# A GNN layer kernel: the source weight taken as a row maximum, and window sums that accumulate in place

## The chip, the cores and the metric

The kernel runs on one core of one Trainium2 chip. The metric is the device time of one execution in microseconds (us). Five engines work side by side and meet through semaphores: TensorE (PE, matrix products), VectorE (DVE), ScalarE (ACT), GpSimd (POOL), and SyncE (SP), which here does nothing but issue transfers (DMAs).

## The reference

Two layers run over one graph: 6250 nodes, 206,250 edges sorted by target, 128 features. In each layer of the first network a weight `ew` is computed for every edge, and then the graph convolution that the change touches:

```python
deg = jax.ops.segment_sum(ew, col, num_segments=N) + 1.0
dinv = jax.lax.rsqrt(deg)
norm = dinv[row] * ew * dinv[col]
agg = jax.ops.segment_sum(norm[:, None] * xw[row], col, num_segments=N)
```

So every edge needs `dinv` of its source node (a look-up in a table of 6250 values), times `ew`, times the source's feature row, summed over the edges of a target. A second network follows, with a plain sum over the neighbours; the change doesn't reach it.

## The kernel before

**Tiling.** The edges, padded, lie in 404 groups of 512 (`GE`), a group in 4 blocks (`SUB`) of 128 edges. Four groups (`U`) make a step, 101 steps (`STEPS`) a round. A group's targets lie in a window of at most 32 nodes (`SW`), so that a block's sum is a product of a 128x32 matrix of weighted one-hots with the block's 128x128 source rows. A bit later the window is added to the accumulator `acc` at the group's base.

**Stages.** A prologue prepares tables and indices; among its last steps it stores `srcp_d`, one bf16 number per edge that is the source's high part, `src // 98` (`HT` = 98). Then, for each of the two graph convolutions, an edge round makes `ew` and writes the gathered source rows to `kept_d` in DRAM (256 KB a group), `degrees` turns the sums of the weights into `dinv` and into `dinv_h`, a 64x98 table of it (in three bf16 pieces, `dinv_h3`), and `sum_kept_round` (L1258 to L1469) sums. `aggregate` calls the last two. `finish_second` ends the second layer; its `codes` on POOL prepare the second network. `reset_windows` clears the accumulators and, once, makes the cell numbers. All stages are closed by a barrier.

**One step of `sum_kept_round`.** All queues run two steps in the loop's body, with two buffers (`par`). What sets the order is the order in which each engine's queue was written, and the semaphores:

- SP, `load(it + 1)`: four source loads (L1289), each a row of 512 numbers from `srcp_d`, broadcast to 64 partitions; two groups (a pair, `q`) share the 128 partitions. They wait until ACT has read the buffer two steps earlier (`s_sq`). Then four loads from `kept_d` (L1295), each of which waits until the sums of the same group two steps earlier are done (`s_sum`).
- ACT: `stage_parts` of the step before (L1331, PSUM to SBUF, 128x512), `one_hots` of two steps ahead (for each pair a Square, L1321, of source part minus partition, and a Relu, L1325, of one minus that: 1 where they agree), and `stage_folded` (L1336). Each pair waits for its own two source loads.
- PE: `look(it + 1)` (L1366), 24 products for each pair of one-hots with `dinv_h3`, which lay for every edge the 98 entries of its source's table row into PSUM; then `sums(it)` (L1379), 16 products, four for each group, every one into a strip of its own; then `fold_windows` of the step before (L1388), four products that add the four strips of a group. Since one queue holds them, the sums can't start before the look-up of the next step has.
- DVE: `window_hits` (L1411), then `pick` (L1420), 16 times: of the 98 entries of an edge the one whose number equals the low part `srct`, by comparing, multiplying and adding up along the row; `weigh` (L1428) and `hot_of` (L1434), which makes the weighted one-hots that the sums of the step wait for.
- POOL: four additions into `acc` (L1459).

## Time and profile before

| | |
|---|---|
| median of three timed runs | 6701.0 us |
| lowest, highest | 6698.0, 6709.38 us |
| span of the profiled execution | 6714.1 us |
| busy: PE, DVE, POOL, ACT | 74%, 59%, 53%, 39% of the span |
| first sums of the two summing rounds | at 2458.4 and 5384.1 us |
| last ones | at 3055.8 and 5975.6 us |

The span is that of one profiled execution, which took a little longer than the timed ones. Busy shares are means over stages that differ: DVE is busy for 59% of the span, but for more in the summing rounds. Issuing a DMA is not counted as busy; SP's rows give the time from the first issue of a row to the end of the last. A row of the windows view has the window, its length, the busy time of PE, of its weight load, DVE, ACT and POOL with the number of instructions (of a single line, only of the engines that it uses), the granted TensorE clock as a share of full speed, the busy share of the DMA engines and GB/s. A row of the source view has the number of instructions, the shortest, median and longest in ns, and the first and last start; under it stands what the engine sat idle for (us, times). A row of a timeline has start, duration, engine, line, operation, output and inputs, number, and in brackets the idle time before it and what ended that. PSUM and SBUF tiles carry the names of the buffers they were cut from, so `pieces`, `counts`, `pt`, `pu`, `pz` and `pd` stand for several tiles each; the line tells which.

### The profile page before, as it was taken

The page shows a single profiled execution, that of the slowest core. Times are in us where ns is not written, and L with a number is a line of the kernel's source. Part 1 is how long each engine was busy: PE and PEld are TensorE (multiplying, and loading weights), DVE is VectorE, ACT ScalarE, POOL GpSimd, SP SyncE. Part 2 cuts the span into 40 slices and gives each one's busy share as a digit, 9 for nine tenths or more (in the row PEclk, how much of TensorE's full clock was granted, in tenths as well). Part 3 has the DMA queues.
Part 4 walks back from the last instruction along what each step waited for, and adds up shares of the span by engine and source line. Part 5 has one row for each costly group of instructions (what it writes and reads, how often), then busy time and mean ns, then how long its engine had stood idle before and what let it go on. Part 6 is the DMA issues. An engine that isn't in the chain of part 4 may idle for free. (4 is left out here: it accounts for less than half of the span.)

```text
span 6714.1 us, 158802 instructions
## 1 busy us (share of the span) xinstructions
PE 4993.9 (74%) x41016; PEld 3317.3 (49%) x41016; DVE 3976.5 (59%) x16487; ACT 2624.4 (39%) x4173; POOL 3591.2 (53%) x4285
## 2 busy tenths in 40 slices
PE   2565566565566658885999999999999577767996
PEld 1222222222222236764666666666666366656885
DVE  4666666666666668885555545555554488883113
ACT  2444444444444435554333333334333255543001
POOL 2777777777777711112777777777777311141000
PEclk6777777777777767676999999999999767768998
DMA  4777777777777747774777777777777477743553
GB/s 110 199 204 199 201 201 199 199 201 201 199 203 200 201 126 220 221 219 123 222 221 219 219 217 220 221 219 221 220 219 220 116 212 220 223 132 138 183 183 124
DMA packets 1122380, 1308.17 MB, mean 195 GB/s; under 512 B 225167, under 2 KB 861175, under 8 KB 1121882
## 3 DMA queue, kind: packets, MB, share of 16 engines
q1 hardware_dynamic: 853994, 791.46, 39.1%
q0 software_dynamic: 155136, 423.83, 24.4%
q10 hardware_dynamic: 113184, 92.13, 5.1%
q8 instruction: 25, 0.41, 0.0%
q14 instruction: 41, 0.34, 0.0%
HBM read 972.33 MB, written 334.56 MB: 195 GB/s over the span
## 5 line engine op out<-in xcount | busy, mean ns | idle before, releaser
L816 POOL DMA_INDIRECT counts<-tab_p,idx x1616 | 1672.5, 1035 | 533.9 <-issue 492.8
L816 POOL DMA_INDIRECT counts<-tab_pr,idx x1616 | 1556.4, 963 | 534.3 <-issue 482.0
L1114 PE MATMUL pz<-tmpb,pieces 96*128 96x64 bf16 x1616 | 132.0, 212 | 965.8 <-DMA counts<-tab_p,idx 641.3
L1459 POOL TENSOR_TENSOR acc<-acc,pieces 128x32 f32 x808 | 200.4, 248 | 1117.9 <-ACT pieces L1336 1015.1
L929 DVE BATCH_NORM_STATS2 st<-pz 128x6 f32<-128x64 f32 x1616 | 252.8, 219 | 871.1 <-PE pz L1085 863.7
L1114 PEld LDWEIGHTS pz<-tmpb,pieces 96*128 96x128 bf16 x1616 | 87.6, 107 | 1203.5 <-issue 1203.0
L1084 PE MATMUL pz<-wz,pieces 96*128 96x65 f32 x3232 | 665.3, 289 | 0.8 <-ACT pieces L1205 0.8
L918 DVE TENSOR_SCALAR counts<-cell_ids,counts 128x950 bf16<-128x950 f16 x1616 | 650.8, 467 | 0.0
L1085 PE MATMUL pz<-wv,pieces 128*128 128x65 f32 x3232 | 644.9, 282 | 0.0
L1205 ACT ACTIVATE pieces<-pu,eub 128x512 f32<-128x512 f32 x404 | 277.8, 688 | 780.7 <-PE pu L1074 778.6
L1124 PE MATMUL pu<-counts,pieces 128*128 128x475 bf16 x1616 | 565.7, 517 | 10.0 <-DVE counts L918 9.9
L1084 PEld LDWEIGHTS pz<-wz,pieces 96*128 96x128 f32 x3232 | 507.2, 197 | 100.0 <-issue 97.7
L1495 PE MATMUL pz<-counts,pieces 128*128 128x247 f16 x4557 | 525.4, 277 | 13.3 <-DMA counts<-counts_d 13.3
L935 DVE TENSOR_TENSOR pieces<-counts,pz 128x256 f32<-128x256 f32 x404 | 170.0, 421 | 606.7 <-PE pz L1114 593.8
L1124 PE MATMUL pt<-counts,pieces 128*128 128x475 bf16 x1616 | 515.1, 480 | 2.1 <-DVE counts L918 2.0
L1085 PEld LDWEIGHTS pz<-wv,pieces 128*128 128x128 f32 x3232 | 510.2, 198 | 0.0
L1074 PE MATMUL pu<-pieces,tmpb 96*128 96x512 f32 x808 | 469.5, 664 | 43.1 <-ACT pieces L1202 41.8
L1495 PEld LDWEIGHTS pz<-counts,pieces 128*128 128x128 bf16 x4557 | 440.1, 97 | 98.5 <-DMA counts<-counts_d 13.4
L1321 ACT ACTIVATE pieces<-counts,neg_p 128x512 f32<-128x512 bf16 x404 | 291.8, 722 | 493.0 <-DMA counts<-srcp_d 474.5
L1420 DVE SCALAR_TENSOR_TENSOR pieces<-iota_t,srct,pt 128x98 f32<-128x98 f32 x1616 | 399.5, 314 | 96.3 <-PE pt L1366 95.3
L1420 DVE SCALAR_TENSOR_TENSOR pieces<-iota_t,srct,pu 128x98 f32<-128x98 f32 x1616 | 399.1, 313 | 0.2
L1102 PE MATMUL pd<-pieces,ones_col 128*1 128x128 f32 x1616 | 383.8, 392 | 4.3 <-DVE acc L995 4.3
(326 smaller groups left out, 8972.4 us busy)
## 6 DMA issues: line engine op xcount, KB each, us to landing
kept_d<-counts SPq DMA_DIRECT2D x808, 256.0 KB
counts<-kept_d SPq DMA_DIRECT2D x808, 256.0 KB
pieces<-rel_d SPq DMA_DIRECT2D x404, 192.0 KB
pieces<-rel_d ACTq DMA_DIRECT2D x404, 192.0 KB
counts<-counts_d SPq DMA_DIRECT2D x93, 698.2 KB, 7.4
counts<-srcp_d SPq DMA_DIRECT2D x808, 64.0 KB
counts_d<-tmpb SPq DMA_DIRECT2D x202, 232.8 KB
counts<-counts_d SPq DMA_DIRECT2D x31, 931.0 KB, 4.8
```

The lines of the kernel that those rows point to most:

```text
L816: pool.indirect_dma_start(out=rows[:, par, u, j, 0:width], out_offset=None, in_=table, in_offset=bass.IndirectOffsetOnAxis(ap=idx[:, 2 * h ...
L918: last = nc.vector.tensor_scalar(new_c[:, u % 2, j, :], cell_ids[:, :], ccol[:, ds(i * SUB + j, 1)], None, ALU.is_equal)
L929: nc.vector.bn_stats(st16[:, u * SUB + j, :], z[:, j, 0:ED])
L1074: nc.tensor.matmul(pu[u % 2][:, :], win[0:WE, par, u, :], tT[0:WE, u, :], start=False, stop=True, skip_group_check=True).then_inc(s_u, 1)
L1084: nc.tensor.matmul(o, tT[0:WE, u, j * P:(j + 1) * P], wz[0:WE, :], start=True, stop=False)
L1085: last = nc.tensor.matmul(o, uT[:, u % 2, j * P:(j + 1) * P], wv[:, :], start=False, stop=True)
L1102: last = nc.tensor.matmul(pd[0][0:1, 0:U * WIN], ones_col[:, :], by_tile(hotd)[:, j, :, :], start=(j == 0), stop=(j == SUB - 1))
L1124: last = nc.tensor.matmul(built[u % 2][:, h, 0:CHALF], new_p[:, u % 2, :, j], new_c[:, u % 2, j, h * CHALF:(h + 1) * CHALF], start=(j == 0 ...
L1205: nc.scalar.activation(uT[:, u % 2, :], pu[u % 2][:, :], ACT.Relu, bias=eub1[:, 0:1]).then_inc(s_urelu, 1)
L1321: nc.scalar.activation(dist, srcp_row[:, slot, :], ACT.Square, bias=neg_p[:, 0:1]).then_inc(s_sq, 1)
L1420: last = nc.vector.scalar_tensor_tensor(junk[:, u * SUB + j, :], iota_t[:, :], srct[:, ds(i * SUB + j, 1)], looked[u][:, j * HT:(j + 1) * ...
L1495: last = nc.tensor.matmul(pz[par][:, 0:CN].rearrange("p (g w) -> p g w", w=CW), h3[:, m, t, :], counts[:, par, :, t * CW:(t + 1) * CW], st ...
```

## The change

The one-hot of a source changes its code. `HT` is 112, so that the high part `src // 112` has 56 values (`HI`) instead of 64, and 8 partitions of each half are free. They carry the 7 bits of the low part and a row of ones. The table that they are multiplied with, `code_tab`, holds 2 or -2 for each bit and column, and the row of ones an offset, so that the code adds 0 in the column that has the edge's low part, and -2 for each bit that differs in the others. The entry of an edge is then the maximum of its row of 112, and `pick` is one reduction for a group instead of four operations.

- In DRAM, `srcp_d` is replaced by `high_d` (bytes) and `bits_d` (8 rows of bytes per edge row). The prologue makes the bits on DVE (`mark_codes` makes the code table) and stores them, in rows 0 to 95 and 96 to 100 apart.
- A step loads the sources in four DMAs still, two broadcast to 56 partitions and two of 8 rows, now each for a half of both pairs; ACT waits for all four before the first pair. `kept_d` comes in two DMAs of two groups, which wait for all sums of two steps earlier.
- The sums of a group go into one strip of 32 rows and accumulate over its four blocks; `parts` is 128x128 instead of 128x512, and one transposition (`turn_sums`) replaces the four fold products.
- `reset_windows` and `codes` lose the operations that put `srct` together again.

On SP, in the last step but one of a round, the loads for the last step stand in this order before (`distance_squared` is `s_sq`, which ACT raises, `sum_done` is `s_sum`, which PE raises):

```order
L1289 DMA counts<-srcp_d 64x512 [waits distance_squared]
L1289 DMA counts<-srcp_d 64x512
L1289 DMA counts<-srcp_d 64x512 [waits distance_squared]
L1289 DMA counts<-srcp_d 64x512
L1295 DMA counts<-kept_d 128x512 [waits sum_done] x4
```

and afterwards so:

```order
L1328 DMA counts<-high_d 56x2x512 [waits distance_squared]
L1331 DMA counts<-bits_d 8x2x512
L1328 DMA counts<-high_d 56x2x512
L1331 DMA counts<-bits_d 8x2x512
L1335 DMA counts<-kept_d 128x2x512 [waits sum_done]
L1335 DMA counts<-kept_d 128x2x512
```

Two kept loads stand where four stood, behind one wait, and the four source loads stand ahead of them behind one wait instead of two.

On PE, in the same step, before (the second pair's look-up, the sums with a wait for each kept load `rows_in1_u`, then the fold; `hot_ready` is raised by DVE, `tile_staged` and `sums_staged` by ACT):

```order
L1366 MATMUL pu<-counts 128x98 [waits dinv_picked,source_one_hot_ready]
L1366 MATMUL pu<-counts 128x98 x23
L1379 MATMUL pz<-counts,pieces 32x128 [waits rows_in1_0,tile_staged,hot_ready]
L1379 MATMUL pz<-counts,pieces 32x128 x3
L1379 MATMUL pz<-counts,pieces 32x128 [waits rows_in1_1]
L1379 MATMUL pz<-counts,pieces 32x128 x3
L1379 MATMUL pz<-counts,pieces 32x128 [waits rows_in1_2]
L1379 MATMUL pz<-counts,pieces 32x128 x3
L1379 MATMUL pz<-counts,pieces 32x128 [waits rows_in1_3]
L1379 MATMUL pz<-counts,pieces 32x128 x3
L1388 MATMUL pd<-counts,pieces 128x32 [waits sums_staged,tile_staged]
L1388 MATMUL pd<-counts,pieces 128x32 x3
```

and afterwards:

```order
L1407 MATMUL pu<-counts 128x112 [waits dinv_picked,source_one_hot_ready]
L1407 MATMUL pu<-counts 128x112 x23
L1421 MATMUL pz<-counts,pieces 32x128 [waits rows_in1_0,rows_in1_1,tile_staged,hot_ready]
L1421 MATMUL pz<-counts,pieces 32x128 x15
L1431 MATMUL pd<-ident,pieces 128x128 [waits sums_staged,tile_staged]
```

The sixteen products stand in one row behind all their waits, and the last row is the transposition, a single product.

The diff, cut to its core:

```diff
...
-                sp.wait_ge(s_srcq, 7)
-                sp.dma_start(srcp_d.rearrange("(p e) -> p e", p=GP), gsrcp).then_inc(s_store, 16)
+                sp.wait_ge(s_code, 2)
+                sp.dma_start(code_d.rearrange("(o b) l -> o b l", o=1), code_row[:, :, 0:HT]).then_inc(s_span, 16)
+                sp.wait_ge(s_span, 32)
+                for h in range(2):
+                    sp.dma_start(code_tab[h * HP + HI:(h + 1) * HP, :], code_d).then_inc(s_store, 16)
+                sp.wait_ge(s_srcq, 7 + BITS)
+                m = GP // 16 * 16
+                for p0, p1 in ((0, m), (m, GP)):
+                    sp.dma_start(high_d.rearrange("(p e) -> p e", p=GP)[p0:p1, :], high8[p0:p1, :]).then_inc(s_store, 16)
+                    for k in range(2):
+                        sp.dma_start(bits_d[p0:p1, 4 * k:4 * k + 4, :], bits8[k][p0:p1, :, :]).then_inc(s_store, 16)
...
                 src_link = chain(dve, s_srcq)
+
+                def mark_codes():
+
+                    for b in range(BITS):
+                        last = nc.vector.memset(code_row[:, b, :], -FAR)
+                    last.then_inc(s_merge, 1)
+                    dve.wait_ge(s_merge, 1)
+                    for b in range(BITS):
+                        row = code_row[:, b, :].rearrange("o (a t s) -> o a t s", t=2, s=1 << b)
+                        last = nc.vector.memset(row[:, :, 1, :], FAR)
+                    last.then_inc(s_code, 1)
+                    dve.wait_ge(s_code, 1)
+                    all_bits = code_row[:, BITS, :]
+                    nc.vector.tensor_reduce(all_bits, code_row[:, 0:BITS, :].rearrange("o b l -> o l b"), axis=AXX,
+                                            op=ALU.add).then_inc(s_merge, 1)
+                    dve.wait_ge(s_merge, 2)
+                    nc.vector.tensor_scalar(all_bits, all_bits, BITS * FAR, -0.5, ALU.add, ALU.mult).then_inc(s_code, 1)
+
...
+                mark_codes()
+                nc.vector.memset(bits8[1][:, 3, :], 1)
+                for b in range(BITS):
+                    src_link(nc.vector.tensor_scalar(bits8[b // 4][:, b % 4, :], low8, b, 1,
+                                                     ALU.logical_shift_right, ALU.bitwise_and))
...
                     if cells:
-                        upper, cell = tmpb[:, :], rawz[:, :]
+                        near, cell = tmpb[:, :], rawz[:, :]
                         link = chain(dve, s_code)
                         nc.vector.tensor_copy(part_row, part_ids[:, :].unsqueeze(2).broadcast_to([P, P, SUB]))
-                        nc.vector.tensor_scalar(upper, srct[:, :], float(NT), None, ALU.is_ge)
+                        nc.vector.tensor_scalar(near, rel[:, :], float(CW - 1), None, ALU.is_le)
                         link(nc.vector.tensor_tensor(cell, idx_all, srct[:, :], ALU.subtract))
-                        link(nc.vector.scalar_tensor_tensor(pcol, cell, 1.0 / NT, upper, ALU.mult, ALU.add))
-                        link(nc.vector.scalar_tensor_tensor(cell, upper, -float(NT), srct[:, :], ALU.mult, ALU.add))
-                        link(nc.vector.scalar_tensor_tensor(cell, cell, float(CW), rel[:, :], ALU.mult, ALU.add))
-                        link(nc.vector.tensor_scalar(upper, rel[:, :], float(CW - 1), None, ALU.is_le))
-                        link(nc.vector.scalar_tensor_tensor(ccol, cell, 1.0, upper, ALU.add, ALU.mult))
+                        link(nc.vector.tensor_scalar(pcol, cell, 1.0 / NT, None, ALU.mult))
+                        link(nc.vector.scalar_tensor_tensor(cell, srct[:, :], float(CW), rel[:, :], ALU.mult, ALU.add))
+                        link(nc.vector.scalar_tensor_tensor(ccol, cell, 1.0, near, ALU.add, ALU.mult))
...
                 def _(sp):
                     def load(it, par):
+                        sp.wait_ge(s_sq, done((it - 2) * PAIRS + PAIRS - 1))
+                        for h in range(2):
+                            slots = srcp_row[h * HP:(h + 1) * HP, par * PAIRS:(par + 1) * PAIRS, :]
+                            sp.dma_start(slots[0:HI, :, :], high_d[ds(it * GROW, GROW)].rearrange(
+                                "(q h e) -> h q e", q=PAIRS, h=2)[h:h + 1, :, :].broadcast_to([HI, PAIRS, GE])
+                            ).then_inc(s_win[par][0], 16)
+                            sp.dma_start(slots[HI:HP, :, :], bits_d[ds(it, 1), :, :].rearrange(
+                                "o b (q h e) -> h (o b) q e", q=PAIRS, h=2)[h, :, :, :]).then_inc(s_win[par][0], 16)
+                        sp.wait_ge(s_sum, sums_to(it - 2))
                         for q in range(PAIRS):
-                            sp.wait_ge(s_sq, done(it * PAIRS + q - 2 * PAIRS))
-                            for h in range(2):
-                                sp.dma_start(srcp_row[h * HP:(h + 1) * HP, par * PAIRS + q, :],
-                                             srcp_d[ds((it * U + 2 * q + h) * GE, GE)].rearrange("(o e) -> o e", o=1)
-                                             .broadcast_to([HP, GE])).then_inc(s_win[par][q], 16)
-                        for u in range(U):
-                            i = it * U + u
-                            sp.wait_ge(s_sum, sums_to(i - 2 * U))
-                            sp.dma_start(rows_kept[:, par, u, :], kept_d[ds(i, 1), :, :].rearrange("o p f -> (o p) f")
-                                         ).then_inc(s_gat[par][u], 16)
+                            sp.dma_start(rows_kept[:, par, 2 * q:2 * q + 2, :],
+                                         kept_d[ds(it * U + 2 * q, 2), :, :].rearrange("g p f -> p g f")
+                                         ).then_inc(s_gat[par][q], 16)
...
                         for q in range(PAIRS):
                             n = it * PAIRS + q
                             slot = par * PAIRS + q
-                            act.wait_ge(s_win[par][q], 32 * (k + 1))
+                            act.wait_ge(s_win[par][0], 64 * (k + 1))
...
                     def stage_parts(it, par):
-                        act.wait_ge(s_sum, sums_to(it * U + U - 1))
+                        act.wait_ge(s_sum, sums_to(it))
                         act.wait_ge(s_fold, done(it - 2))
-                        nc.scalar.activation(parts[:, par, :], parts_bank[par][:, 0:U * D], ACT.Copy).then_inc(s_stage, 1)
+                        nc.scalar.activation(parts[:, par, :], parts_bank[par][:, 0:D], ACT.Copy).then_inc(s_stage, 1)
...
                         pe.wait_ge(s_hot, done(it))
                         pe.wait_ge(s_stage, done(it - 2))
-                        for u in range(U):
-                            pe.wait_ge(s_gat[par][u], 16 * (k + 1))
-                            for j in range(SUB):
-                                nc.tensor.matmul(parts_bank[par][j * SW:(j + 1) * SW, u * D:(u + 1) * D],
-                                                 hotw[:, par, :, u * SUB + j],
-                                                 rows_kept[:, par, u, j * D:(j + 1) * D],
-                                                 start=True, stop=True).then_inc(s_sum, 1)
-
-                    def fold_windows(it, par):
+                        for q in range(PAIRS):
+                            pe.wait_ge(s_gat[par][q], 16 * (k + 1))
+                        for j in range(SUB):
+                            for u in range(U):
+                                mm = nc.tensor.matmul(parts_bank[par][u * SW:(u + 1) * SW, 0:D],
+                                                      hotw[:, par, :, u * SUB + j],
+                                                      rows_kept[:, par, u, j * D:(j + 1) * D],
+                                                      start=(j == 0), stop=(j == SUB - 1))
+                                if j == SUB - 1:
+                                    mm.then_inc(s_sum, 1)
+
+                    def turn_sums(it, par):
                         pe.wait_ge(s_stage, done(it))
                         pe.wait_ge(s_staged, done(it - 2))
-                        for u in range(U):
-                            mm = nc.tensor.matmul(fold_bank[par][:, u * SW:(u + 1) * SW], parts[:, par, u * D:(u + 1) * D],
-                                                  fold, start=True, stop=True)
-                        mm.then_inc(s_fold, 1)
+                        nc.tensor.transpose(turned_bank[par][:, 0:U * SW], parts[:, par, :], ident[:, :]).then_inc(s_fold, 1)
 
...
                         i = it * U + u
                         dve.wait_ge(s_look, looked_to(it * U + u // 2 * 2 + 1))
                         dve.wait_ge(s_w, done(it - 1))
-                        for j in range(SUB):
-                            last = nc.vector.scalar_tensor_tensor(
-                                junk[:, u * SUB + j, :], iota_t[:, :], srct[:, ds(i * SUB + j, 1)],
-                                looked[u][:, j * HT:(j + 1) * HT], ALU.is_equal, ALU.mult,
-                                accum_out=wd[:, u * SUB + j:u * SUB + j + 1])
-                        last.then_inc(s_pick, 1)
+                        nc.vector.tensor_reduce(wd[:, u * SUB:(u + 1) * SUB],
+                                                looked[u][:, 0:SUB * HT].rearrange("p (j t) -> p j t", j=SUB),
+                                                axis=AXX, op=ALU.max).then_inc(s_pick, 1)
...
 
                     def codes():
                         link = chain(pool, s_code)
-                        pool.wait_ge(s_upper, 2)
+                        pool.wait_ge(s_upper, 1)
                         link(nc.gpsimd.tensor_scalar(ew[:, :], ew[:, :], 1.0 / NT, 0.25, ALU.mult, ALU.add))
                         link(nc.gpsimd.tensor_scalar(ew[:, :], ew[:, :], ROUND, ROUND, ALU.add, ALU.subtract))
-                        link(nc.gpsimd.tensor_tensor(ew[:, :], ew[:, :], code[:, :], ALU.add))
-                        link(nc.gpsimd.tensor_scalar(code[:, :], code[:, :], -float(NT * CW), 1.0, ALU.mult, ALU.add))
-                        link(nc.gpsimd.tensor_scalar(srct[:, :], srct[:, :], float(CW), None, ALU.mult))
-                        link(nc.gpsimd.tensor_tensor(srct[:, :], srct[:, :], code[:, :], ALU.add))
+                        link(nc.gpsimd.tensor_scalar(srct[:, :], srct[:, :], float(CW), 1.0, ALU.mult, ALU.add))
                     for c in range(NC):
...
                     nc.vector.tensor_tensor(ew[:, :], idx_all, srct[:, :], ALU.subtract).then_inc(s_upper, 1)
-                    nc.vector.tensor_scalar(code[:, :], srct[:, :], float(NT), None, ALU.is_ge).then_inc(s_upper, 1)
...
                     link(nc.vector.reciprocal(dinv[:, :], dinv[:, :]))
                     link(nc.vector.reciprocal(dinv_h, dinv_h))
-
+                    link(nc.vector.tensor_scalar(dinv_h, dinv_h, is_high[:, 0:1], None, ALU.mult))
                     link(nc.vector.tensor_copy(dinv_h3[:, 0, :], dinv_h))
                     link(nc.vector.tensor_tensor(rest_h[:, 0, :], dinv_h, dinv_h3[:, 0, :], ALU.subtract))
                     link(nc.vector.tensor_copy(dinv_h3[:, 1, :], rest_h[:, 0, :]))
                     link(nc.vector.tensor_tensor(rest_h[:, 1, :], rest_h[:, 0, :], dinv_h3[:, 1, :], ALU.subtract))
                     link(nc.vector.tensor_copy(dinv_h3[:, 2, :], rest_h[:, 1, :]))
+                    link(nc.vector.tensor_tensor(dinv_h3[:, 0, :], dinv_h3[:, 0, :], code_tab[:, :], ALU.add))
                     link(nc.vector.tensor_tensor(big, h_sb[:, :, :], bc_t(dinv), ALU.mult))
 
...
```

## Rows read from the trace of the kernel before

**Rows 1.** The page's first line: the profiled span.

```profile
span 6714.1 us, 158802 instructions
```

**Rows 2.** Busy time of 2500 to 2900: all, L1379 alone, L1420 alone.

```profile
2500.00:2900.00 400.00, 327.90 (x5896) 278.06 (x5896) 345.31 (x2347) 226.69 (x403) 66.39 (x268) 0.70 0.73 220
...
2500.00:2900.00 400.00, 116.06 (x2144) 85.27 (x2144) 0.70 0.73 220
...
2500.00:2900.00 400.00, 260.42 (x2144) 0.70 0.73 220
```

**Rows 3.** The sums' line (L1379) in round one, idle time before it, and round two.

```profile
L1379 PE MATMUL pz<-counts,pieces x3232: 272/417/445, 2458.4 to 3055.8; 128*32 128x128 f32 x191
...
  DVE pieces L1434: 0.2, 1
...
L1379 PE MATMUL pz<-counts,pieces x3232: 272/417/445, 5384.1 to 5975.6; 128*32 128x128 f32 x191
```

**Rows 4.** Waits, 2500 to 2900: us in total, times, longest.

```profile
ACT pieces L1321 <- DMA counts<-srcp_d: 148.4, 67, 3.1
...
PE pu L1366 <- ACT counts L1325: 34.1, 50, 0.9
```

**Rows 5.** Timeline, SP's queue: start, us, line, operation.

```profile
2646.33 2.18 SPq L1295 DMA_DIRECT2D counts<-kept_d  x4
2649.26 2.55 SPq L1289 DMA_DIRECT2D counts<-srcp_d  x4
2652.10 2.18 SPq L1295 DMA_DIRECT2D counts<-kept_d  x4
```

**Rows 6.** Timeline, ACT, first and fourth of one pass.

```profile
2652.85 0.72 ACT L1321 ACTIVATE pieces<-counts,neg_p 128x512 f32<-128x512 bf16 x1 [2.21 <-DMA counts<-srcp_d]
...
2655.27 0.63 ACT L1325 ACTIVATE counts<-pieces 128x512 bf16<-128x512 f32 x1
```

**Rows 7.** Timeline, PE, from sums to sums.

```profile
2645.39 1.95 PE L1379 MATMUL pz<-counts,pieces 128*32 128x128 f32 x32
...
2650.76 1.11 PE L1379 MATMUL pz<-counts,pieces 128*32 128x128 f32 x32
...
2656.03 1.16 PE L1366 MATMUL pu<-counts 64*128 64x98 bf16 x24 [0.40 <-ACT counts L1325]
...
2657.12 1.43 PE L1379 MATMUL pz<-counts,pieces 128*32 128x128 f32 x32
```

**Rows 8.** Timeline, SP and ACT at the start of either round.

```profile
2444.85 2.84 SPq L1289 DMA_DIRECT2D counts<-srcp_d  x4
...
2448.77 0.72 ACT L1321 ACTIVATE pieces<-counts,neg_p 128x512 f32<-128x512 bf16 x1 [3.95 <-DMA counts<-srcp_d]
...
5349.47 2.40 SPq L1289 DMA_DIRECT2D counts<-srcp_d  x4
...
5352.62 0.72 ACT L1321 ACTIVATE pieces<-counts,neg_p 128x512 f32<-128x512 bf16 x1 [3.18 <-DMA counts<-srcp_d]
```

**Rows 9.** Windows, 120 to 130: busy of five engines, clock, DMA share, GB/s.

```profile
120.00:130.00 10.00, 0.00 (x0) 0.00 (x0) 0.00 (x0) 0.00 (x0) 0.00 (x0) 0.50 0.06 26
```

**Rows 10.** Timeline, SP and DVE at the prologue's end.

```profile
112.63 0.29 SPq L490 DMA_DIRECT2D srcp_d<-tmpb  x1
...
133.51 0.18 DVE L755 COPY iota_row<-iota_row 128x32 f32<-128x32 f32 x1 [50.27 <-PEq L344]
```

**Rows 11.** Timeline, DVE, two passes of the reset of the windows.

```profile
147.15 1.84 DVE L772 SCALAR_TENSOR_TENSOR rawz<-tmpb,srct 128x1616 f32<-128x1616 f32 x1
...
150.90 1.00 DVE L774 TENSOR_SCALAR tmpb<-rel 128x1616 f32<-128x1616 f32 x1
```

**Rows 12.** Timeline, PE, last operation of the second round.

```profile
5978.67 1.91 PE L1388 MATMUL pd<-counts,pieces 128*128 128x32 f32 x8 [0.85 <-ACT pieces L1331]
```

**Rows 13.** Groups of instructions (count, busy us, mean ns): a reduction.

```profile
L944 DVE TENSOR_REDUCE zl<-pieces 128x4 f32<-128x256 f32 x404 | 169.7, 420 | 22.5
```

**Rows 14.** Timeline, POOL, before the second layer.

```profile
6029.21 3.60 POOL L1837 TENSOR_TENSOR ew<-ew,tmpb 128x1616 f32<-128x1616 f32 x1
```

99 lines of the change are left out of this document (53 added, 46 removed).

## The prediction

> **What bounds the kernel now.** The profiled execution spans 6714.1 us [rows 1], the median of the three timed runs is 6701.0; I work with differences and apply them to the median. The change's weight lies in `sum_kept_round`, which runs twice with 101 steps. Its sums start from 2458.4 to 3055.8 us and from 5384.1 to 5975.6 [rows 3]: 597.4 and 591.5 us over 100 steps each, 5.94 us a step, some 1190 us in all. So 0.1 us a step is 20 us.
>
> The first view to read there is the busy time of the engines in 400 us of the first round [rows 2]: VectorE (DVE) 345 us, 86%, more than any other. That makes the picks (L1420, 260.42 us over 67 steps, 3.9 us a step) look like the bound, and the change shortens just them. The second view says otherwise. Of the 101 sums of the first round, one waited for the hot weights that DVE makes (L1434), for 0.2 us [rows 3]. If DVE set the pace, PE would wait for it in nearly each step. PE waits instead for the one-hots of ScalarE (ACT) before the second look-up of a step, 50 times in 67 [rows 4], and ACT itself waits 148.4 us in all, in each of the 67 steps, for the `srcp_d` rows to land [rows 4].
>
> The third view, one pass in order of time, shows why those rows come late: a loop that runs over two steps. The sums that start at 2645.39 [rows 7] free a kept buffer. SP's kept loads wait for them and start at 2646.33, 0.94 later; four issues take 2.18 [rows 5]. Behind them in the same queue stand the source loads of the next step, from 2649.26 on, 0.75 us after the last kept issue. ACT has the first pair at 2652.85, 3.59 after their first issue, and ends its fourth operation at 2655.27 + 0.63 = 2655.90 [rows 6], 3.05 later. The look-up starts 0.13 later, at 2656.03, and the sums stand right behind it, at 2657.12 [rows 7], 1.09 later. The sum is 0.94 + 2.18 + 0.75 + 3.59 + 3.05 + 0.13 + 1.09 = 11.73 us for two steps, against a mean of 2 x 5.94 = 11.88. A path that fills the period has no room, so a term that the change alters moves the step by half its alteration.
>
> **The change part by part: the loop.** Four terms alter.
>
> (a) The kept loads wait for other sums. Before, the first one waits for the first group's four products, and the groups end one after the other. Afterwards every group's last product stands in the last quarter of the burst, and both kept loads wait for the four of them. A burst takes 1.73 us on average (116.06 us over 67) [rows 2], between 1.11 and 1.95 [rows 7]. With a hand-over of 0.13, as from ACT to PE above, the first kept load starts 1.86 after the sums, instead of 0.94. In a pass with a short burst SP was late itself before (2650.76 to 2652.10, 1.34 [rows 5, 7]), and there nothing is lost. I take +0.9, between +0.75 and +1.15. The granted TensorE clock of the stretch, 0.70 [rows 2], is a mean over its two levels, and I leave it there.
>
> (b) Two kept issues take the place of four. At 0.545 each that is 1.09, and the pause behind the last one falls away: 1.0 instead of 2.18, so -1.15; if an issue of twice the rows takes longer, only -0.9, at best -1.25.
>
> (c) Before, ACT needs two of the four source loads; afterwards it needs all four. The four issues took 2.55 [rows 5], so the pair was out after 1.27 and landed 2.3 later. At the rounds' starts, where no kept load stands ahead, ACT began 3.92 and 3.15 after the first issue [rows 8], which less half of 2.84 and of 2.40 is 2.5 and 1.95. Afterwards the last issue ends at 2.4 (between four at kept's pace, 2.2, and 2.55). For the landing I take 2.05, near the lower row, since the last load is one of eight short rows and ACT's data have half the bytes. That is 4.45 instead of 3.59: +0.85, between +0.55 (2.2 + 1.95) and +1.45 (2.55 + 2.5).
>
> (d) The look-up before the sums has 112 columns instead of 98: 1.09 x 14/98 = +0.15, between +0.1 and +0.2. ACT's four operations keep their shape, with bytes in place of bf16 as input: 0, at most 0.1 either way.
>
> The sum is 0.9 - 1.15 + 0.85 + 0.15 = +0.75 us per loop, +0.37 a step, **+75 us** over 200 steps. The ends add up to +0.15 and +1.85, which is +15 and +185, but not all of them lie at one end at a time.
>
> What is taken away lies beside this loop. The sixteen picks become four reductions over 448 values, 0.6 us each or 2.4 a step (L944 takes 0.42 for 256 values [rows 13]; scaled by values that is 0.74, less what each operation costs anyhow): 1.5 us a step off DVE, which nobody waited for. The staging copy on ACT and the four fold products stand behind the sums, away from the loop. The saving counts only where a round drains.
>
> **Outside the loop.** (e) Each drain ends with the last fold, 1.91 us [rows 12], which becomes one transposition of some 0.5, and with the last step's picks, 1.5 shorter at most and not always last: -2.5 a round, -5 in all. (f) The reset of the windows loses two passes over 1616 values and makes one cheaper: 1.84, 1.00 and the difference of these two [rows 11], -3.7. (g) The prologue ends with the store of `srcp_d`, issued at 112.63; the next stage's first DVE operation comes at 133.51 [rows 10]. From 120 to 130 us nothing else runs, and the store moves 26 GB/s at a DMA share of 0.06 [rows 9]. Afterwards 1.86 MB are stored instead of 0.41, in parts of 96 and of 5 rows, behind a small table that goes to DRAM and back (some 2.5 us, as a landing in (c)). At the 220 GB/s of [rows 2], where the loads of 128 rows run, this takes 8.5 us; with eight issues of about 0.55, of which half lies beside the transfer, the end comes about 14.5 us after 112.63, against 20.9 now: -6. At the store's own 26 GB/s it would be 72 us, and +55. I take the first, since 96 rows are nearer to the 128. The Trainium skill has a rule on this (DMA: Bandwidth & Descriptors, section "Why a DMA increments its semaphore by 16 and not by 1"): a transfer is spread over the largest number of engines, up to 16, that divides the slowest dimension of both its sides. For 101 rows it gives 1 engine, and the trace agrees with its share of 0.06, a sixteenth; for 96 rows it gives 16, and the sum would be the one that I took. (h) DVE's added work in the prologue, seven bit extractions of 2048 values (1.84 x 2048/1616 = 2.3 each [rows 11]) and some 6 us of small ones, 22 us, lies in a pause of 50.27 us [rows 10]; without that cover it would cost the 22. (i) Before the second layer GpSimd loses three operations like the one of 3.60 [rows 14] and DVE a pass; which of them end last there I did not trace: 0 to -5, taken as -3, and +1 for two more small links on DVE ahead of each round. Together -5 - 3.7 - 6 - 2 = **-17 us**, between -24 and -8.
>
> The forecast is 6701 + 75 - 17 = **6759 us**.
>
> **The rivals.** *The loop stays as long* (0.14): the terms fall to their low ends, above all (c), so that it grows by 0 to 0.3 us. That is 0 to +30, less 17: 6684 to 6714, mostly inside the band. For it: the queue drains while SP waits in (a), and half the bytes follow. Against it: the landing must then be the shortest that I saw.
>
> *Faster by the same loop* (0.10): the place is again the landing of the four source loads. Is it under 1.5 us after the last issue, then (c) is at most +0.3 and the loop +0.2 or less; with a hand-over in (a) that is no later than SP was anyhow, it is -0.2 to 0, which with the -17 gives 6650 to 6687. It decides from a loop of about 11.9 us on, and no row has such a landing.
>
> *DVE is the bound after all* (0.02): then 1.5 us a step go, 300 us in all, 6385. The single wait for L1434 [rows 3] speaks against it.
>
> *Much slower* (0.04): the stores of 96 rows run at 26 GB/s, 6759 + 61 = 6820, or the rows of eight land 1 us later, which is +100, 6860.
>
> **How the numbers follow.** The forecast's own case, 6715 to 6835, has 0.70. What differs by under 0.2% (13 us) a measurement of this kernel can't tell from no change: faster 0.12, the same 0.14, slower 0.74. The range leaves out the DVE case, the far end of (a) to (d) together and most of the faster case: 6685 to 6835.
>
> **What would show it.** In the profile of the changed kernel the step of the round is about 6.3 us; kept issues start 1.9 us after the sums' start and end 1.0 later; ACT's first operation comes 4.4 us after the first source issue, and ACT still waits for a DMA in every step; DVE idles over 2 us a step; the sums wait for L1434 nowhere. The first stage after the prologue starts near 127 us. It is wrong if the step is under 6.0, and then (a) or (c) shows which term was too long; if DVE has no idle time, the loop was never the bound.

## The result, and the profile after

The changed kernel takes 6744.0 us (median of four runs, 6741.0 to 6749.7), against 6702.2 (median of four) for the kernel before on the same chip: a ratio of 1.0062, 95% interval 1.0048 to 1.0077. It is 42 us slower. The forecast was 6759, 58 us slower, between 6685 and 6835.

The page's first line has the profiled span, as [rows 1]:

```profile
span 6739.2 us, 145348 instructions
```

The two profiled executions differ by 25.1 us, less than the medians, since that of before lay 12 us over its median and that of after 5 us under. By stage, from the starts of the first and the last instruction of each:

| stretch | before | after | difference |
|---|---|---|---|
| to the first edge row | 156.7 | 150.9 | -5.8 |
| edge round one, not changed | 2221.1 | 2214.4 | -6.7 |
| to the first sums | 80.6 | 81.7 | +1.1 |
| first summing round | 597.4 | 623.8 | +26.4 |
| to the second round's first sums (edge round two in it) | 2328.3 | 2315.2 | -13.1 |
| second summing round | 591.5 | 622.4 | +30.9 |
| rest | 738.5 | 730.8 | -7.7 |

The edge rounds are not changed, and yet the first is 6.7 us shorter. Its first and last pass on DVE, the kernel before and then the one after (source view: count, ns, first and last start):

```profile
L918 DVE TENSOR_SCALAR counts<-cell_ids,counts x1616: 451/464/697, 156.7 to 2377.8; 128x950 bf16<-128x950 f16 x180
```

```profile
L957 DVE TENSOR_SCALAR counts<-cell_ids,counts x1616: 451/464/703, 150.9 to 2365.3; 128x950 bf16<-128x950 f16 x180
```

In four of the experiments below the same stretch took 2221.5, 2213.8, 2202.4 and 2216.5 us, so it scatters by some 10 us about its mean from one execution to the next. What the change does outside the summing rounds is therefore better read item by item than as a remainder. The rounds themselves scatter less (595.6 and 592.6 us in an execution that left them as they were, below).

The sums of the two rounds (as [rows 3]), with what DVE made them wait for in round one:

```profile
L1421 PE MATMUL pz<-counts,pieces x3232: 272/318/428, 2447.0 to 3070.8; 128*32 128x128 f32 x191
...
  DVE pieces L1472: 1.3, 1
...
L1421 PE MATMUL pz<-counts,pieces x3232: 272/285/428, 5386.0 to 6008.4; 128*32 128x128 f32 x191
```

The step grew from 5.94 to 6.23 us, +57 us over the two rounds. The busy time of 2500 to 2900 us (as [rows 2]: PE, PEld, DVE, ACT, POOL, then granted clock, DMA share, GB/s), all instructions and then the sums alone:

```profile
2500.00:2900.00 400.00, 241.31 (x5156) 191.57 (x5152) 226.06 (x445) 193.93 (x383) 62.09 (x254) 0.76 0.58 189
...
2500.00:2900.00 400.00, 92.24 (x2020) 68.85 (x2016) 0.76 0.58 189
```

DVE fell from 345 to 226 us of 400, so the picks did become cheap, and the time went the other way. The waits of that stretch (as [rows 4]: total, times, longest):

```profile
ACT pieces L1362 <- DMA counts<-bits_d: 183.5, 64, 5.7
...
DVE wd L1460 <- PE pt L1407: 133.1, 49, 4.9
...
PE pu L1407 <- ACT counts L1366: 14.1, 39, 0.8
```

ACT waits for its source rows in each of the 64 steps, as before, and now DVE waits for the look-up: 133 us, about what it gained (119). A group's reduction takes 0.62 us (source view, shortest, median, longest in ns), four of them 2.5 a step:

```profile
L1460 DVE TENSOR_REDUCE wd<-pt x202: 612/616/627, 2441.1 to 3067.0; 128x4 f32<-128x448 f32 x101
```

One loop in order of time, as [rows 5 to 7]: SP's queue, then ACT's first and fourth operation, then PE.

```profile
2650.90 0.99 SPq L1335 DMA_DIRECT2D counts<-kept_d  x2
...
2652.18 0.34 SPq L1328 DMA_DIRECT2D counts<-high_d  x1
...
2654.11 0.68 SPq L1331 DMA_DIRECT2D counts<-bits_d  x1
...
2655.08 1.01 SPq L1335 DMA_DIRECT2D counts<-kept_d  x2
...
2656.82 0.72 ACT L1362 ACTIVATE pieces<-counts,neg_p 128x512 f32<-128x512 uint8 x1 [4.94 <-DMA counts<-bits_d]
...
2659.24 0.63 ACT L1366 ACTIVATE counts<-pieces 128x512 bf16<-128x512 f32 x1
...
2648.66 1.94 PE L1421 MATMUL pz<-counts,pieces 128*32 128x128 f32 x32
...
2652.38 1.11 PE L1421 MATMUL pz<-counts,pieces 128*32 128x128 f32 x32
...
2660.00 1.30 PE L1407 MATMUL pu<-counts 64*128 64x112 bf16 x24 [0.26 <-ACT counts L1366]
...
2661.23 1.94 PE L1421 MATMUL pz<-counts,pieces 128*32 128x128 f32 x32
```

From the sums at 2648.66 to the kept loads at 2650.90 are 2.24; two issues, 0.99; a pause of 0.29; from the first source issue at 2652.18 to ACT's first operation 4.64, of which the last issue ends at 2654.79; ACT 3.05; the hand-over 0.13; the look-up 1.23 to the sums at 2661.23. That is 12.57 us, two steps of 6.28. The sums of 2652.38 belong to the other parity. They follow 3.7 us after the first, and the next come 8.9 later: the steps now come in pairs, since both parities share SP's queue, and the later of the two only waits its turn there. That doesn't alter the period.

The prologue's end (as [rows 9 and 10]): SP's first new store, the last of them, and DVE's first operation of the next stage; then the windows row of 122 to 127 us.

```profile
116.79 0.76 SPq L495 DMA_DIRECT2D code_d<-rawz  x1
...
122.43 3.06 SPq L504 DMA_DIRECT2D bits_d<-acc  x2
...
131.47 0.18 DVE L796 COPY iota_row<-iota_row 128x32 f32<-128x32 f32 x1 [34.13 <-PEq L349]
```

```profile
122.00:127.00 5.00, 0.00 (x0) 0.00 (x0) 0.00 (x0) 0.00 (x0) 0.00 (x0) 0.50 0.83 258
```

From the first store to the next stage 14.68 us pass, instead of 20.88, and the stores move 258 GB/s at a DMA share of 0.83. The last transposition of the second round, in place of the last fold [rows 12]:

```profile
6009.42 0.39 PE L1431 MATMUL pd<-ident,pieces 128*128 128x128 f32 x1 [0.54 <-ACT pieces L1372]
```

### The profile page after: what moved, and what is told of

Its sections match the earlier page's. It is cut to its first block and busy times, and to the rows that moved or that the text cites. A ratio compares the mean times of both kernels' runs of the same rounds, so it can differ in the third digit from the quotient of the medians.

```text
span 6739.2 us, 145348 instructions
## 1 busy us (share of the span) xinstructions
PE 4748.7 (70%) x39602; PEld 3067.4 (46%) x39602; DVE 3661.4 (54%) x10860; ACT 2558.5 (38%) x4173; POOL 3570.8 (53%) x4281
## 5 line engine op out<-in xcount | busy, mean ns | idle before, releaser
L957 DVE TENSOR_SCALAR counts<-cell_ids,counts 128x950 bf16<-128x950 f16 x1616 | 650.3, 466 | 0.0
L1407 PE MATMUL pt<-counts 64*128 64x112 bf16 x4848 | 222.2, 263 | 487.3 <-ACT counts L1366 487.1
L1362 ACT ACTIVATE pieces<-counts,neg_p 128x512 f32<-128x512 uint8 x404 | 291.5, 722 | 617.4 <-DMA counts<-bits_d 598.7
L974 DVE TENSOR_TENSOR pieces<-counts,pz 128x256 f32<-128x256 f32 x404 | 169.9, 421 | 595.6 <-PE pz L1153 571.7
L1460 DVE TENSOR_REDUCE wd<-pt 128x4 f32<-128x448 f32 x404 | 233.3, 619 | 443.6 <-PE pt L1407 441.5
L1407 PEld LDWEIGHTS pt<-counts 64*128 64x128 bf16 x4848 | 181.1, 123 | 526.7 <-issue 472.7
```

The lines of the kernel that those rows point to most:

```text
L957: last = nc.vector.tensor_scalar(new_c[:, u % 2, j, :], cell_ids[:, :], ccol[:, ds(i * SUB + j, 1)], None, ALU.is_equal)
L1362: nc.scalar.activation(dist, srcp_row[:, slot, :], ACT.Square, bias=neg_p[:, 0:1]).then_inc(s_sq, 1)
L1407: mm = nc.tensor.matmul(looked[2 * q + h][:, j * HT:(j + 1) * HT], v[h * HP:(h + 1) * HP, j, :], dinv_h3[h * HP:(h + 1) * HP, k, :], start ...
L1460: nc.vector.tensor_reduce(wd[:, u * SUB:(u + 1) * SUB], looked[u][:, 0:SUB * HT].rearrange("p (j t) -> p j t", j=SUB), axis=AXX, op=ALU.ma ...
```

## The experiments

The theory: a step is half of a loop that goes from the sums over the wait of the kept loads, SP's issues (kept, then source), the landing of the source rows, ACT and the look-up to the sums two steps on. The change lengthens two of its terms and shortens one, and what it saves on DVE lies beside it. The rivals: DVE's work sets the step; or the waits that the change adds are hidden, and the time comes from something else.

### DVE's work alone

```diff
+                    link(nc.vector.memset(wd[:, :], 1.0))
...
-                        for j in range(SUB):
+                        for j in range(SUB // 2):
                             last = nc.vector.scalar_tensor_tensor(
```

> The kernel before with 8 of a step's 16 picks left out (half of the source weights are then the constant 1). It takes 8 x 0.24 = 1.9 us a step off VectorE and nothing else. The loop theory (kept wait, kept issues, source issues, landing, ScalarE, look-up, sums): the step stays at 5.94 us, and only the drains of the two rounds lose some 2 us each: 6698 us, between 6685 and 6710. The VectorE theory: 1.9 us a step over 200 steps, some 6320 us. ScalarE waits for its source rows as before by the first.

Measured: 6700.9 us, ratio 0.9989 (0.9980 to 0.9999). The windows row of 2500 to 2900, then the source view of the first round's sums:

```profile
2500.00:2900.00 400.00, 335.25 (x5913) 284.18 (x5915) 225.47 (x1273) 226.87 (x404) 65.84 (x268) 0.68 0.73 221
```

```profile
L1379 PE MATMUL pz<-counts,pieces x3232: 272/418/445, 2459.3 to 3054.9; 128*32 128x128 f32 x191
```

DVE's busy time fell by 120 us in 400, as much as the whole change takes from it, and the rounds took 595.6 and 592.6 us instead of 597.4 and 591.5. DVE did not set the step of the kernel before.

### The terms of the loop one by one

Term (c), the wait for all four source loads:

```diff
-                                             .broadcast_to([HP, GE])).then_inc(s_win[par][q], 16)
+                                             .broadcast_to([HP, GE])).then_inc(s_win[par][0], 16)
...
-                            act.wait_ge(s_win[par][q], 32 * (k + 1))
+                            act.wait_ge(s_win[par][0], 64 * (k + 1))
```

> The kernel before, with one edit: ScalarE waits for all four source loads of a step before the first pair, as in the changed kernel; same work and loads. It prices term (c) alone. The loop theory: two more issues (half of 2.55 = 1.27 us) in a loop of two steps, +0.64 us a step, +127 us over 200 steps: 6829 us, between 6790 and 6850. A theory in which the landing or the source loads are hidden: no change, 6702 us.

Measured: 6817.1 us, ratio 1.0155 (1.0139 to 1.0172), +109. The sums of the two rounds:

```profile
L1379 PE MATMUL pz<-counts,pieces x3232: 272/417/442, 2453.3 to 3100.1; 128*32 128x128 f32 x191
...
L1379 PE MATMUL pz<-counts,pieces x3232: 272/417/441, 5429.6 to 6078.0; 128*32 128x128 f32 x191
```

646.8 and 648.4 us, 6.48 a step, +0.53: somewhat less than the 0.64 of two issues, as the landing behind the last issue (2.27) is shorter than that behind the second was (3.99 less 1.27). From the first source issue to ACT it took 4.81 us on average over 61 loops, against 3.99 over 67 loops before.

Term (a), the wait for the whole step's sums:

```diff
-                            sp.wait_ge(s_sum, sums_to(i - 2 * U))
+                            sp.wait_ge(s_sum, sums_to((it - 2) * U + U - 1))
```

> The kernel before, with one edit: each of the four kept loads waits for all four groups' sums of two steps earlier instead of its own group's. It prices term (a) alone. The loop theory: the first kept load starts at 1.73 + 0.3 = 2.05 us after the sums' start on average instead of 0.99, +1.06 for two steps, +0.53 a step, +106 us less what SyncE's own lateness hides: 6790 us, between 6765 and 6815. A theory in which the wait is hidden, since the kept rows are needed only 8 us later: no change, 6705 us.

Measured: 6814.1 us, ratio 1.0165 (1.0148 to 1.0182), +113. The first kept load started 2.15 us after the sums on average over 61 loops, against 0.99, and the step grew by 0.55 us (648.4 and 650.3 us a round), about half of it. A transfer that is needed only a step later held up what stood behind it in the queue.

Term (b), two kept loads for four, with half of (a):

```diff
-                        for u in range(U):
-                            i = it * U + u
-                            sp.wait_ge(s_sum, sums_to(i - 2 * U))
-                            sp.dma_start(rows_kept[:, par, u, :], kept_d[ds(i, 1), :, :].rearrange("o p f -> (o p) f")
-                                         ).then_inc(s_gat[par][u], 16)
+                        for q in range(PAIRS):
+                            sp.wait_ge(s_sum, sums_to((it - 2) * U + 2 * q + 1))
+                            sp.dma_start(rows_kept[:, par, 2 * q:2 * q + 2, :],
+                                         kept_d[ds(it * U + 2 * q, 2), :, :].rearrange("g p f -> p g f")
+                                         ).then_inc(s_gat[par][q], 16)
...
-                            pe.wait_ge(s_gat[par][u], 16 * (k + 1))
+                            if u % 2 == 0:
+                                pe.wait_ge(s_gat[par][u // 2], 16 * (k + 1))
```

> The kernel before, with the kept rows loaded in two transfers of two groups, each waiting for the sums of its pair. It gives term (b) with half of (a). The loop theory: the first wait +0.45, the issues 1.0 instead of 2.18, -0.7 for two steps, -0.35 a step, -70 us, cut by VectorE, which needs 5.57 us a step: 6645 us, between 6625 and 6670. If the number of issues doesn't matter: 6705 us or up to 40 us more.

Measured: 6671.7 us, ratio 0.9961 (0.9947 to 0.9975), -30: the right sign, half the size, and just outside the range. The issues fell from 2.18 to 1.14, as expected, and the wait grew by 0.30; but ACT began 4.27 after the first source issue instead of 3.99 (70 loops), and it waited for these loads in each step. So 0.28 of the gain came back as a longer landing. In the run on term (a), where four kept loads were issued in 1.89 us, ACT began 4.12 after it: the sooner the kept loads were out, the later the source loads behind them landed. Why is not shown.

Part of (a) undone in the changed kernel, by exchanging the loops of the sums:

```diff
-                        for q in range(PAIRS):
-                            pe.wait_ge(s_gat[par][q], 16 * (k + 1))
-                        for j in range(SUB):
-                            for u in range(U):
+                        for u in range(U):
+                            if u % 2 == 0:
+                                pe.wait_ge(s_gat[par][u // 2], 16 * (k + 1))
+                            for j in range(SUB):
...
-                        sp.wait_ge(s_sum, sums_to(it - 2))
                         for q in range(PAIRS):
+                            sp.wait_ge(s_sum, sums_to(it - 2) - U + 2 * q + 2)
```

> The changed kernel with the sums' loops exchanged: each group's four products stand together and accumulate, one group after the other, and each kept load waits for its own pair. Undoes part of (a) and keeps the accumulation. The loop theory: the second kept load still waits for the last group, as now, but its forerunner is out by then: some 0.5 us less for two steps, -0.25 a step, -50 us: 6694 us, between 6680 and 6730. It is slower than 6744 if products that follow each other into one strip take longer.

Measured: 6802.2 us, ratio to the kernel before 1.0154 (1.0137 to 1.0172), 58 us slower than the changed kernel. Three bursts of sums on PE:

```profile
2647.13 2.57 PE L1421 MATMUL pz<-counts,pieces 128*32 128x128 f32 x32
...
2655.77 3.78 PE L1421 MATMUL pz<-counts,pieces 128*32 128x128 f32 x32
...
2661.03 2.56 PE L1421 MATMUL pz<-counts,pieces 128*32 128x128 f32 x32
```

These take 2.56 to 3.78 us instead of 1.11 to 1.94; the mean over 61 loops is 3.09 instead of 1.47, at a granted clock of 0.85 instead of 0.76. The same sixteen products run in less than half the time when neighbours go into four different strips than when four in a row accumulate into one. The first kept load came 2.46 us after the sums' start on average over 60 loops, later than 2.27 in the changed kernel. So the order that the change chose, in which all groups end together, is the cheaper one of these two, and the late release of the kept buffers is its price.

### The loop cut

The source loads need nothing from the sums; their buffer is free when ACT has read it. Issued ahead of the kept loads they leave the loop:

```diff
...
                     def step(it, par, k, before, left):
+                        if left > 2:
+                            load_src(it + 2, par)
                         if left > 1:
-                            load(it + 1, 1 - par)
+                            load_kept(it + 1, 1 - par)
-                    load(0, 0)
+                    load_src(0, 0)
+                    load_kept(0, 0)
+                    load_src(1, 1)
...
```

`load_src` and `load_kept` are the two halves of `load`. In the kernel before:

> The kernel before with one reordering on SyncE: the source loads of step s+2 are issued ahead of the kept loads of step s+1, so that they no longer stand behind the wait for the sums of step s-1. Same loads, same buffers. The loop theory: the loop is cut, and VectorE is next with 5.57 us of work a step without waits: 5.6 to 5.7 us a step, -50 to -70 us, 6640 us (6620 to 6670); ScalarE hardly waits for a DMA, the sums wait for the hot weights (L1434) in most steps. If the loop was not the bound: 6702 us.

Measured: 6632.5 us, ratio 0.9884 (0.9867 to 0.9900), 76 us less than the kernel before on the same chip (6708.1). The sums of the first round and what made them wait:

```profile
L1385 PE MATMUL pz<-counts,pieces x3232: 272/417/443, 2442.8 to 3001.2; 128*32 128x128 f32 x191
...
  DVE pieces L1440: 41.1, 70
```

The step fell to 5.58 us in the first round, what was expected of DVE alone, and the sums waited for its hot weights 70 times in 101 instead of once [rows 3]. The second round took 577.9 us, 5.78 a step. In the changed kernel:

> The changed kernel with the same reordering on SyncE. The loop theory: with the loop cut the saving on VectorE counts at last; a step is bounded by VectorE (3.9 us), TensorE (about 4.1 at a mean clock) or by the way from the sums over the kept loads to the sums two steps on (about 8 us for two steps): 4.2 to 5.0 instead of 6.24 us a step, -250 to -400 us from 6744, which is 6340 to 6490. A theory by which the changed kernel's step is held by something else, such as the transfers themselves: within 60 us of 6744.

Measured: 6372.1 us, ratio 0.9489 (0.9473 to 0.9504), 5.1% faster than the kernel before and 372 us below the changed one. The source view of the sums of both rounds, with a wait of the first, then the windows row of 2500 to 2900:

```profile
L1427 PE MATMUL pz<-counts,pieces x3232: 272/273/428, 2449.7 to 2886.1; 128*32 128x128 f32 x191
...
  DMA counts<-kept_d: 3.5, 9
...
L1427 PE MATMUL pz<-counts,pieces x3232: 272/273/428, 5192.2 to 5647.0; 128*32 128x128 f32 x191
```

```profile
2500.00:2900.00 400.00, 272.95 (x7158) 214.08 (x7159) 312.86 (x623) 267.53 (x532) 93.65 (x368) 0.93 0.79 259
```

The step is 4.36 us in the first round, 4.55 in the second. With the loop cut, most of what the change takes off DVE counts: between the two kernels with the loads ahead the step fell by 1.2 us, where DVE's busy time in the kernels without it fell by 1.6 a step (345 us over 67 steps, 226 over 64). The two differ by 260 us, and this version beats both kernels.

### What holds the step then

In that kernel SP issues all the time: 2.6 us for the source loads, 1.0 for the kept ones and two pauses make about the step. Two kernels moved the kept loads to another queue, with the line `act.dma_start` or `pool.dma_start` in `load_kept`, called behind `stage_parts` on ACT, or ahead of the four additions on GpSimd.

```diff
...
                         if before:
                             stage_parts(it - 1, 1 - par)
+                        if left > 1:
+                            load_kept(it + 1, 1 - par)
```

> The changed kernel with the source loads ahead, and the two kept loads of a step issued from ScalarE's queue (behind its copy of the sums, which waits for the same sums) instead of SyncE's. The theory that the cut loop leaves SyncE's issuing as the bound (source issues 2.6, kept issues 1.0 and two pauses of 0.3 to 0.6, together 4.4 us a step, about the step itself): SyncE is down to 3.1 us, VectorE (3.9) or ScalarE (2.9 and two issues of some 0.5) is next, 3.9 to 4.1 us a step, -60 to -100 us: 6290 us, between 6270 and 6320. If the landing of the rows holds the step: 6372 us, and slower by what ScalarE loses.

Measured: 6402.7 us, ratio to the kernel before 0.9552 (0.9536 to 0.9568), 31 us slower than with SP. The first round's sums and their wait:

```profile
L1427 PE MATMUL pz<-counts,pieces x3232: 272/273/428, 2449.6 to 2901.5; 128*32 128x128 f32 x191
...
  DMA counts<-kept_d: 42.7, 72
```

Relieving SP of the kept issues gave nothing. But the experiment brought a wait of its own: the sums now wait for the kept rows 72 times instead of 9, since the loads stand behind ACT's one-hots. So it doesn't show whether SP's issues held the step before.

```diff
                     def step(it, par, k, before, left):
+                        if left > 1:
+                            load_kept(it + 1, 1 - par)
                         pool.wait_ge(s_staged, done(it))
```

> The same with the two kept loads issued from GpSimd's queue, ahead of its four additions. GpSimd is busy for 1.0 us a step there and has the time; an indirect load costs it about 1.0 us (960 to 1035 ns each in the kernel before), so two take 2 us and the additions come later, which nobody waits for. By the theory that SyncE's issuing is the bound: VectorE's 3.9 us is next, 6290 us, between 6260 and 6330. If it isn't: 6372 us.

Measured: 7786.1 us, ratio 1.1622 (1.1603 to 1.1642). GpSimd's last addition of a step, its two loads, and the sums that wait for them:

```profile
2654.00 0.24 POOL L1504 TENSOR_TENSOR acc<-acc,pieces 128x32 f32 x1 [0.17 <-POOL acc L1504]
...
2655.05 1.42 POOL L1489 DMA_DIRECT2D counts<-kept_d  x2 [0.81 <-issue]
...
2660.85 1.94 PE L1417 MATMUL pz<-counts,pieces 128*32 128x128 f32 x32 [7.25 <-DMA counts<-kept_d]
```

The loads for the sums of step s+1 stand behind the additions of step s-1, and these come at the end of that step's chain: the transposition of step s-1 stands on PE behind the sums of step s, ACT copies its result, and the additions wait for the copy. The loads are issued at 2655.05, the sums begin at 2660.85, with 7.25 us of idle time ahead: one step in 11.5 us. Here the cost of an issue on GpSimd (1.42 us for two) was not the point; the place in the queue was. Neither kernel came near the 6290 us forecast for the case that SP's issues were the bound. The other forecast fits with ACT's queue (6372 us and more by what ACT loses), and is wrong too with GpSimd's (6372). What holds the step of 4.4 us, out of SP's issues, the way over the kept rows, ACT's wait for the source rows and DVE's 3.9 us, is open; no run here tells them apart. From 2500 to 2900 us ACT still waited for its source rows 84 times with SP issuing all loads and 87 times with the kept loads on ACT, nearly once a step.

### The prologue's store

```diff
-                sp.dma_start(srcp_d.rearrange("(p e) -> p e", p=GP), gsrcp).then_inc(s_store, 16)
+                for p0, p1 in ((0, GP // 16 * 16), (GP // 16 * 16, GP)):
+                    sp.dma_start(srcp_d.rearrange("(p e) -> p e", p=GP)[p0:p1, :], gsrcp[p0:p1, :]).then_inc(s_store, 16)
...
```

> The kernel before, with the prologue's store of one number per edge (404 KB) in two parts, of 96 and of 5 rows. It prices term (g)'s mechanism. If 96 rows run as the 128-row loads do, the time from the issue to the next stage falls from 20.9 to some 6 us, and nothing else alters: -15 us, 6690 us, read from the profile rather than the clock. If the parts go at 26 GB/s too, the time from issue to stage stays over 19 us: 6705 us.

Measured: 6685.4 us, ratio 0.9975 (0.9965 to 0.9984). SP's queue there, the two parts and the next stage's load:

```profile
112.71 0.80 SPq L491 DMA_DIRECT2D srcp_d<-tmpb  x2
...
119.33 0.29 SPq L751 DMA_DIRECT2D base_sb<-base_d  x1
```

6.6 us lie between them, where 21.7 lay before (112.63 [rows 10] to 134.33, the next stage's load): -15, as expected. The same bytes take a third of the time when the count of rows is 96 and 5 instead of 101. That there are now two stores and not one is not what does it: at the old store's share of 0.06, two at a time would make 0.12, and the windows row of 113 to 116 us shows 0.53 and 154 GB/s:

```profile
113.00:116.00 3.00, 0.00 (x0) 0.00 (x0) 0.00 (x0) 0.00 (x0) 0.00 (x0) 0.50 0.53 154
```

## Why the prediction was right, point by point

**The bound.** Right. The picks on DVE were not it, though DVE was the busiest engine: half of them left out gave 0.1%. The two rows that had told it were the single wait of the sums for L1434 and ACT's wait in each step [rows 3, 4].

**The terms.** The averages over the loops of 2500 to 2900 us, from the timelines of SP, ACT and PE, 67 loops before (the first from the sums at 2501.94) and 64 after (the first from 2498.21):

| term | before | after | difference | forecast |
|---|---|---|---|---|
| (a) sums to first kept load | 0.99 | 2.27 | +1.28 | +0.9 |
| (b) kept issues | 2.18 | 1.01 | -1.17 | -1.15 |
| pause | 0.52 | 0.43 | -0.09 | 0 |
| (c) first source issue to ACT | 3.99 | 4.59 | +0.60 | +0.85 |
| (d) ACT to the sums, with the look-up | 4.24 | 4.27 | +0.03 | +0.15 |
| sum | 11.92 | 12.56 | +0.64 | +0.75 |

Half of 0.64 over 200 steps is 64 us, and the rounds grew by 57, where 75 was forecast. Three terms were mis-sized, in part against each other: (a) was set 0.38 too low, (c) 0.25 and (d) 0.12 too high. The mechanism was right; that the sum came this close is partly luck. (a): the hand-over from PE to SP's first issue is 0.30 behind the last product (2648.66 + 1.94 to 2650.90), not the 0.13 that I took from ACT to PE, and the second parity starts later still, behind SP's own issues. (c): I set the after value, 4.45, against 3.59 of a single pass; the mean of before was 3.99, so the pass that I chose was a short one. The value after was 4.59: the four issues took 2.63 instead of 2.4, and the landing behind the last of them 1.97, where I had taken 2.05. (d): the look-up's 14 more columns cost 0.14 where both ran at the lower clock (1.16 [rows 7] and 1.30 us), but the granted clock of the stretch rose from 0.70 [rows 2] to 0.76, and more of the second look-ups ran at the higher one, in under 0.9 us: 29 of 64 instead of 17 of 67. On average the sums came 0.97 us behind that look-up's start, against 0.96 before. Why the clock rose is not shown: PE was less busy here (241 us of 400), but with the loads ahead it was busier (273) and the clock 0.93.

**Outside the loop.** (g) From the store to the next stage 14.68 us passed instead of 20.88, -6.2 against -6, and the split store showed the mechanism. But the next stage began at 131.47 us and not near 127, only 2.0 earlier than before, because SP came to that store 4.2 us later (116.79 instead of 112.63). This is not scatter: in the seven profiles with the old prologue or its split store SP came to it at 112.3 to 114.3, in the five with the new prologue at 115.7 to 118.1.

It is (h), which was put at nothing because DVE's new work runs in its pause. The pause did cover it on DVE, which has 34 us left of 50; but while the seven bit extractions ran, POOL's casts and subtractions beside them took two to five times as long, and SP's table stores wait for their results. Before, POOL, then SP:

```profile
83.94 0.40 POOL L442 CAST q_parts<-counts 128x256 bf16<-128x256 f32 x1 [5.04 <-DMA tab_q<-q_parts]
84.42 0.67 POOL L444 TENSOR_TENSOR q_rest<-counts,q_parts 128x256 f32<-128x256 f32 x1
...
79.03 7.63 SPq L487 DMA_DIRECT2D tab_q<-q_parts  x3
```

and afterwards, DVE, POOL and SP:

```profile
85.54 9.97 DVE L768 TENSOR_SCALAR acc<-tmpb 101x2048 uint8<-101x2048 uint8 x7
...
85.11 1.84 POOL L447 CAST q_parts<-counts 128x256 bf16<-128x256 f32 x1 [6.43 <-DMA tab_q<-q_parts]
87.03 1.52 POOL L449 TENSOR_TENSOR q_rest<-counts,q_parts 128x256 f32<-128x256 f32 x1
...
95.85 0.67 POOL L453 TENSOR_TENSOR q_parts<-q_rest,q_parts 128x256 bf16<-128x256 f32 x1
...
79.01 12.84 SPq L492 DMA_DIRECT2D tab_q<-q_parts  x3
```

SP came to these three stores at the same time in both, and left them 5.2 us later. POOL began 1.2 us later, behind the landing of an earlier store; the rest is its longer operations. With the end of the last extraction, at 95.5, they are back at 0.67, and all five profiles with the new prologue show casts of over 1.3 us there, none of the seven others one over 0.40. By what way the one engine slows the other no run shows. The extractions themselves were cheaper than forecast, 9.97 us for the seven instead of 2.3 each.

(f) From the next stage's first DVE operation to the edge round's first pass it took 19.4 us instead of 23.2 (131.47 to 150.9, 133.51 to 156.7), -3.8 against -3.7. (e) The last fold of 1.91 is a transposition of 0.39, -1.5 a round. (i) was not measured by itself; the rest behind the second round's last sums, with (i) and a drain of (e) in it, took 736.6 to 738.8 us in the six profiles with the old code and all its picks, and 730.8 to 733.5 in the five with the new. Taken as a remainder, 42 - 57 = -15 us lie outside the summing rounds, against the -17 forecast, within the scatter that the edge round shows. Item by item it is 5.8 up to the first edge row, 1.5 in the first drain and some 6 in the rest, about 13: what (h) cost, the rest made good in part.

**The rivals.** "Faster" needed a landing under 1.5 us behind the last source issue, "the same" one near 1.95 and (a) at its low end. The landing was 1.97, but (a) came out above its high end (+1.15). DVE as the bound fell with half the picks.

**The Trainium skill** (DMA: Bandwidth & Descriptors, section "Why a DMA increments its semaphore by 16 and not by 1") lets 96 rows be spread over 16 engines and 101 over one. The trace agrees: a DMA share of 0.83 and 258 GB/s at the new stores, 0.06 and 26 GB/s at the old one [rows 9].

## What to carry to other kernels

Look for the engine that the others wait for before pricing work on the busiest one: here DVE was busy for 86% of a stage, and leaving out half of its picks gained 0.1%. When every engine has idle time, follow one pass from a resource's release to its next use; two steps' worth of latencies in one DMA queue can be the bound, and then merging transfers or waits lengthens the step if the merged wait ends later. Loads that wait for nothing late belong ahead of those that do: this one reordering was worth 76 us in the kernel before, and 372 in the changed one. And work put into an engine's pause need not be free: look at what runs beside it on the other engines.

## What the runs showed of the hardware

Sixteen products into four strips of one bank took 1.11 to 1.94 us when neighbours went into different strips, and 2.56 to 3.78 in the three bursts shown when the four products of a strip stood together and accumulated. A store of 404 KB took some 15 us less in parts of 96 and 5 rows than in one of 101. ACT began 3.99, 4.12 and 4.27 us after the first source issue when the kept loads ahead were out in 2.18, 1.89 and 1.14 us, which was not expected; the last of the three has two loads of twice the size instead of four. While DVE ran seven passes over 2048 bytes a row, POOL's casts of 256 values a row took 1.27 to 1.84 us instead of 0.40, and its subtractions 1.52 instead of 0.67.
